# GpSimd computes two of eight low parts of the probabilities and adds the output bias to x earlier in the chunk

**Trace summary.** The page is one execution under the profiler, slowest core; times in us unless marked ns, Lnnn a source line. Parts: engine busy times, 40 slices in busy tenths (PEclk is TensorE's granted clock), DMA queues, the critical chain, the costliest instruction groups (busy, mean ns, idle before and its releaser), DMA issues.

```text
span 519.1 us, 16876 instructions
## 1 busy us (share of the span) xinstructions
PE 457.8 (88%) x6271; PEld 418.9 (81%) x6271; DVE 394.5 (76%) x1696; ACT 338.9 (65%) x743; POOL 251.2 (48%) x403
## 2 busy tenths in 40 slices
PE   3679799989999898999889898989989898999865
PEld 2669788979888887979788797979888797989755
DVE  2456859696988879797968879696978779798951
ACT  3555876766767686766647676766757676675640
POOL 3615454453647465454637455453647445354400
PEclk9977889999999999999989999999999899999987
DMA  8824105151422414151422405151332405141000
GB/s 235 260 70 129 23 10 151 44 159 44 116 86 65 117 41 142 44 158 45 135 60 61 128 23 158 45 158 44 111 91 67 116 22 160 43 139 45 2 21 24
DMA packets 49332, 46.64 MB, mean 90 GB/s; under 512 B 4840, under 2 KB 48876, under 8 KB 49244
## 3 DMA queue, kind: packets, MB, share of 16 engines
q1 hardware_dynamic: 49248, 45.52, 30.5%
HBM read 8.54 MB, written 4.19 MB: 25 GB/s over the span
## 4 chain that ended last, share of the span: by engine, by line
PE 43%; DVE 17%; SPq 9%; issue 9%; ACT 8%; POOL 7%; DMA 5%; POOLq 0%; ACTq 0%; DVEq 0%
PE ps_d L405 29%; SPq L352 5%; DVE raw_i L927 4%; SPq L348 4%; DMA q_aug<-q_parts 4%; DVE p_lo L934 4%; PE ps_s L510 4%; PE ps_t L526 3%; POOL x_bo L1086 3%; PE ps_t L530 3%; DVE tanh_g L940 2%; ACT qk_f L744 2%; POOL q_parts L1076 2%; DVE h_f L944 1%; ACT k_parts L744 1%
## 5 line engine op out<-in xcount | busy, mean ns | idle before, releaser
L405 PE MATMUL ps_d<-xT_hi,w_hi 128*128 128x256 f32 x512 | 144.6, 305 | 16.0 <-DVE h_f L944 6.4
L927 DVE CUSTOM_DVE_ANT_0 raw_i<-ps_s,mask_rows 128x128 bf16<-128x128 f32 x512 | 117.2, 284 | 25.3 <-PE ps_s L510 25.2
L405 PE MATMUL ps_d<-xT_lo,w_hi 128*128 128x256 f32 x512 | 134.4, 286 | 0.0
L767 ACT ACTIVATE raw_i<-ps_t 128x512 f32<-128x512 f32 x128 | 77.0, 602 | 78.0 <-PE ps_t L530 78.0
L405 PEld LDWEIGHTS ps_d<-xT_hi,w_hi 128*128 128x128 f32 x512 | 99.8, 195 | 22.0 <-DVE h_f L944 10.3
L934 DVE TENSOR_TENSOR p_lo<-raw_i,p_hi 128x512 bf16<-128x512 f32 x128 | 101.0, 789 | 7.0 <-ACT p_hi L773 6.8
L405 PEld LDWEIGHTS ps_d<-xT_lo,w_hi 128*128 128x128 f32 x512 | 99.9, 195 | 0.0
L1091 POOL TENSOR_TENSOR h_lo<-h_f,h_hi 128x256 fp32r<-128x256 f32 x96 | 78.0, 819 | 22.2 <-ACT h_hi L784 22.2
L773 ACT ACTIVATE p_hi<-raw_i 128x512 bf16<-128x512 f32 x128 | 80.8, 631 | 4.1
L526 PE MATMUL ps_t<-max_rows,mask_sel 112*128 112x128 bf16 x512 | 75.8, 223 | 0.1
L530 PE MATMUL ps_t<-q_aug,k_aug 97*128 97x64 bf16 x1024 | 75.2, 193 | 0.0
(11 more groups left out here) (114 smaller groups left out, 1117.0 us busy)
## 6 DMA issues: line engine op xcount, KB each, us to landing
k_aug<-k_parts SPq DMA_DIRECT2D x96, 160.0 KB, 2.8
q_aug<-q_parts SPq DMA_DIRECT2D x96, 128.0 KB, 2.7
x_in<-in_L_attn_x SPq DMA_DIRECT2D x16, 256.0 KB, 2.9
out_rows_dram<-out_rows SPq DMA_DIRECT2D x16, 256.0 KB, 2.2
v_win<-v_win SPq DMA_DIRECT2D x16, 136.0 KB, 2.5
v_win<-v_win SPq DMA_DIRECT2D x32, 68.0 KB, 2.1
raw_qkv<-in_L_attn_Wqkv SPq DMA_DIRECT2D x1, 768.0 KB, 6.3
raw_i<-in_L_ffn_w_gate SPq DMA_DIRECT2D x1, 768.0 KB, 9.2
```

What stands on the lines that cost most here:

```text
L405: mm = pe.matmul(dst, a, m, start=first and n == 0, stop=last and n == len(pairs) - 1, skip_group_check=True)
L767: act.activation(p_f[:, u % 2], ps_t[u % 2][:], ACT.Exp).then_inc(s_exp, 1)
L927: ins = dve.tensor_tensor_reduce(masked[:, u % 2, i], ps_s[u % 2][:, i * P:(i + 1) * P], mask_rows[:], -1.0, -2.0 * NEG, ALU.add, ALU.min, ...
```

**Starting point.**

| what | value |
|---|---|
| launch, median of 3 | 519.31 us |
| profiled execution: its own time, and its span | 520.93 us, 519.1 us |
| PE, DVE, ACT, POOL busy | 88%, 76%, 65%, 48% |
| DVE p_lo = p_f - p_hi (128x512, L934) | x128, 101.0 us, mean 789 ns |
| POOL q_parts low, a subtraction 128x512 into bf16 (L1076) at 245.76 | 1.15 us |
| PE's idle time before L405, released by DVE h_f and by DVE v_f | 6.4 us and 4.3 us |
| PE's idle time before L510, released by DMA q_aug and put down to issue | 5.6 us and 4.3 us |
| chain that ended last, by engine | PE 43%, DVE 17%, SPq 9%, issue 9%, ACT 8%, POOL 7%, DMA 5% |

**Task.**

```python
xn = layernorm(x)
q, k, v = split_heads(xn @ Wqkv.T + bqkv)          # 16 heads of 16
s = q @ k.T / sqrt(16); s = where((j <= i) & (j >= i - 63), s, -inf)
attn = merge_heads(softmax(s) @ v) @ Wo.T + bo
ffn = (silu(xn @ wg.T) * (xn @ wu.T)) @ wd.T       # wg, wu, wd: int32 / 127
out = x + attn + ffn
```

**Patch.** Slots 0 and 7 of every chunk get their low part of the probabilities from GpSimd instead of VectorE, with a semaphore of its own; `low_done(n)` gives the semaphore and count that stand for slot n. In GpSimd's order the bias addition moves from behind the parts of the maxima to ahead of the remainders of q and k.

```diff
+        def on_pool(n):
+            return n % 8 in (0, 7)
+
+        def low_done(n):
+            c, k = n // 8, n % 8
+            return (s_plo_pool, 2 * c + (2 if k == 7 else 1)) if on_pool(n) else (s_plo, 6 * c + k)
...
@@ TensorE, weighted_v
-                pe.wait_ge(s_plo, n + 1)
+                pe.wait_ge(*low_done(n))
@@ ScalarE, exponentials
-                wait(act, s_plo, n - 1)
+                if n >= 2:
+                    act.wait_ge(*low_done(n - 2))
@@ VectorE, p_low
+                if on_pool(n):
+                    return
@@ GpSimd
+            def p_low(n):
+                pool.wait_ge(s_phi, n + 1)
+                pool.tensor_tensor(p_lo[:, n % 2], p_f[:, n % 2], p_hi[:, n % 2], ALU.subtract).then_inc(s_plo_pool, 1)
+
             def step(c, b):
+                if not is_first(c):
+                    p_low(8 * c - 1)
                 h_low(c, b, 2)
+                p_low(8 * c)
...
                 h_low(c, b, 4)
                 h_low(c, b, 5)
+                if not is_last(c):
+                    add_bo(c + 1, 1 - b)
                 if not is_last(c, 2):
                     qk_rest(c + 2, 0)
                     qk_rest(c + 2, 1)
                     qk_low(c + 2, 0)
                 if not is_last(c):
                     max_parts(TPC * c + 2, 0)
-                    add_bo(c + 1, 1 - b)
                     h_low(c + 1, 1 - b, 0)
...
             sweep(step)
+            p_low(8 * NC - 1)
```

More of the change, by code:

```diff
@@ L255, in layer_program @@
         s_plo = sem("s_plo")
+        s_plo_pool = sem("s_plo_pool")
         s_pv = sem("s_pv")
```

**Outcome.** The edit saved 5.6% of the run time.

The changed kernel takes 487.3 us (median of 4 runs, 485.93 to 491.52) against 518.49 us (median of 4); the ratio is 0.9439, 95% interval 0.934 to 0.9537. That is 31 us less by the medians and 29 by the ratio; 497 was forecast, with a range of 488 to 509.

The account below looks back on a forecast made before the run. TensorE's matrix products were taken as the bound, busy 26.8 of 28.3 us in an undisturbed chunk. About 14 us from the bias move plus 12 from two subtractions, about 22 of 26 kept, gave 497 us, range 488 to 509.

Parts of the forecast that it names:

- The gate on the copies: SyncE's copies into q_aug and k_aug wait behind the bias addition; moved ahead, it lets them start about 2.7 us earlier.
- The size of the whole bias move: Wait before slot 3's scores covered: 1.1 us a chunk, about 14 us over 13 to 15 chunks.
- The second term: Two subtractions leave VectorE in slots 0 and 1; v_f and h_f come earlier: 0.8 us a chunk, 12 us over 15.
- GpSimd's side: The two subtractions cost GpSimd about 1.16 us each and finish before the products that read them, off the path.
- The discount: About 22 of the 26 us are kept, since some idle time will find another releaser.
- the first term: The bias addition's move, which lets the copies before slot 3's scores start earlier: about 14 us.
- The way to the other side: In-order GpSimd holds a product back, 1 us in each of 16 chunks, copies still late: about 530 us; slower 0.04.
- The clock: No separate term; a chunk of 31.64 us at clock 0.95 was set beside an undisturbed 28.31 at 1.00.

**Why the prediction was right, and where it was off.**

The main cause of the measured 31 us is that the 12 copies that lay out q and k for the next chunk no longer wait behind the bias addition. TensorE stood for them before the scores of slot 3, and where it stood long it lost clock too. It is the largest part and the condition of the rest: three copies put ahead of that wait, with GpSimd and VectorE as before, took 504.7 us (ratio 0.9746), 13 of the 29 us that the ratio gives, and the changed kernel with its copies held back again took 541.6 us (ratio 1.0415 instead of 0.9439). The whole bias move alone took 498.3 us, ratio 0.9598: 21 of the 29 us, the 8 beyond the copies because VectorE's subtraction for slot 7 no longer runs beside GpSimd's. The low parts bring the remaining 8 us by the ratios, 11 by the medians, and only because the copies are early.

**The gate on the copies** (the bias addition, not the scores by key, holds the copies; moved, they start 2.7 us earlier): right. In the kernel before they started 2.75 us after the exponential of slot 7. In the changed kernel the first copy is issued at 208.18 us and the exponential of slot 7 starts at 208.25. The kernel before with only SyncE's order changed, three copies ahead of the load of x, took 504.7 us (ratio 0.9746): 13 us from the gate alone, against the 14 forecast.

**The size of the whole bias move** (14 us): too small, it measured 21. Its own terms, 1.1 us over 13 to 15 chunks, give 14 to 16. The forecast took a chunk of 28.31 us, in which TensorE hardly stood for copies, as what would remain. In that chunk VectorE's subtraction for slot 7 still ran beside two subtractions of GpSimd and took 1.09 us. With the bias addition moved, GpSimd is done sooner and the same subtraction takes 0.68 to 0.72 us; slot 1 fell from 3.16 to 2.75 us and the chunk to 27.8. With SyncE's order changed but GpSimd's kept, it stayed at 1.08 us and slot 1 at 3.19. That they hinder each other is also a rule of the Trainium skill, page "SBUF — State Buffer", section "Who interferes with whom": a VectorE instruction with two SBUF inputs contends with a GpSimd instruction that reads SBUF, since its second input comes through an interface that they share. The trace agrees where GpSimd's subtraction was under way first: 1.09 us, against 0.72 us beside 0.17 us of it. Where GpSimd's bias addition began 0.11 us behind VectorE's subtraction, this took 0.70 us.

**The second term** (0.8 us a chunk, 12 us, from two subtractions leaving VectorE ahead of v_f and h_f): right in its size, in part by luck, since the waits that it added up were not the ones that went. The wait for v_f, booked here with 0.34 us, had already gone with the bias move (13 waits, 4.3 us in all, before; one of 0.2 us left in that run); of the 0.47 us for h_f, 0.24 us stayed. The rest came from places that the forecast did not name, among them 0.24 us for p_hi before the product with v in slot 1 and 0.10 us for y in slot 2. On top of the bias move it measured 11 us by the medians (498.3 to 487.3 us) and 8 by the ratios, 0.9 to 1.0 us a chunk, in slots 1 and 2 alone. With slot 0's subtraction moved and slot 7's back on VectorE the kernel took 492.2 us: each has its part.

**GpSimd's side** (1.16 us each, finished before the products that read them): right. They took 1.17 and 1.16 us and ended at 240.10 and 241.91, the products with v of those slots began at 240.64 and 242.90; slot 0 kept its length, 3.97 us, which it would not have done with a late low part.

**The discount** (22 kept of 26 us, for idle time that finds another releaser): this step failed. Almost nothing was given back: TensorE stood 0.32 and 0.41 us for the copies in two of the 13 full chunks, and with a longer slot 2 in one more chunk that is about 1 us in all, not 4. Slots 3 to 7 kept their lengths within 0.02 us where the clock had held, and slot 1 came down to 2.26 us, the length of slot 6, which holds the same work; the copies, 2.7 us earlier, left room for the 0.9 us by which TensorE comes sooner. With that and the first term too small, 487.3 us came out 10 us under the forecast, just below its range (by the ratio, 489 us, just inside it).

**The way to the other side** (about 530 us if GpSimd holds a product back and the copies stay late): its two conditions were tested. Its terms, 1 us in each of 16 chunks on top of 519 us, add up to 535. With the low parts moved and the bias addition left late the kernel took 537.5 us. The product held back was the smaller part, 0.8 us in slot 0; when SyncE's order was changed in that kernel too, so that the copies started early, it took 500.1 us with those 0.8 us still there. The rest is the late copies and the clock behind them. The prediction added its two terms as if each stood by itself, which hid this: the second term, without the first, costs 19 us (3.7%) instead of the 12 us of gain that were booked.

**The clock** had no term of its own. The forecast saw a chunk of 31.64 us at a clock of 0.95 and put its excess into an average. With the low parts moved and the bias addition left late, TensorE stood 1.52 to 2.18 us before slot 3 in 12 of 13 chunks; the granted clock was 0.72 or 0.73 over the 6 us behind the stand, once 0.50, and slot 3 grew from 3.9 to about 5.4 us, once to 6.75. Where that happens, it costs about 1.5 us on top of the stand. The Trainium skill, page "TensorE: Matmul & The Clock Gate", section "HAM oscillation — how this bites in real kernels", describes this for a loop whose every tile waits 3 to 5 us for its data: each tile then starts at the low clock again. The trace agrees in kind, with shorter waits: when the copies were held back in the changed kernel, TensorE waited 1.6 to 2.7 us for them, and the slot behind took 5.4 us or more in 12 of 13 chunks; behind a wait of 1.62 us it kept its 3.92 us.

**What to carry to other kernels.**

Where a queue works in order, look at what stands ahead of the transfers that the bottleneck needs: an addition of 1.7 us, which the copies did not need, held back 12 of them; letting three of them go ahead of it gave 13 us by the order of one queue alone. Before work is taken off an engine upstream of a transfer that is already late, the transfer has to start earlier; otherwise the saved time becomes a longer stand, and the stand may take TensorE's clock with it. Read a chunk by the starts of one repeated instruction per slot: lengths that repeat within 0.05 us in most chunks show the effect of each edit far better than totals whose interval is 2% wide.

**What was not expected of the hardware.**

The loss of clock is not proportional to the stand, nor does the length of the stand settle it. In the traces of the two kernels and of the six experiments, between 70 and 470 us, stands of up to 0.92 us before the scores by query left the granted clock at 1.00 over the 6 us behind them. Of four stands of 1.21 to 1.25 us one was followed by 0.72 and three by 1.00; two of them, of 1.21 us each, stand in the kernel before, and they went different ways. Of 26 stands of 1.5 to 2.7 us all but one, of 1.62 us, were followed by 0.50 to 0.73. So about 1 us more of standing in each chunk turned a gain of VectorE's time into a kernel 3.7% slower.
